# Expert loop reordered on TensorE with PSUM banks of its own; tokens of groups 4 to 15 found by block ends and fetched counts

## The edit

The tokens of groups 4 to 15 are found in two steps. The columns of the running counts are put in the order of the tokens, in 32 blocks of 32, and written to a table in DRAM. Twelve narrow matmuls spread only the block ends; VectorE counts the full blocks (blocks_of_slots), GpSimd fetches for each slot the 32 counts of its block (gather_counts), and VectorE counts within it in groups 1, 2, 4 and 7 of the loop (tokens_in_blocks). The late rank matmuls and the counts on ScalarE go. In the loop, up matmuls and hidden transpose lie in bank 4 (columns 0 to 191 and 256 to 383), down matmuls in bank 5, row transposes in bank 6. The rows' copy to SBUF moves from VectorE to ScalarE. On TensorE the rows of the next group are transposed right behind the up matmuls, and the up matmuls of the next group stand right behind the down matmuls; the third combine comes a group later, so one-hot and parts have three buffers instead of two. The helpers up, transpose_hidden and down hold the matmuls of before.

```diff
+CHUNKS = [(0, 2), (2, 4), (4, 6), (6, 8), (8, 12), (12, 16)]
+chunk_of = lambda g: [g < hi for _, hi in CHUNKS].index(True)
+YB = 3
...
+            sp.wait_ge(cumc_act, 1)
+            sp.wait_ge(cumc_dve, 1)
+            sp.dma_start(cumtab.rearrange("(e a) i -> e (a i)", e=E), cumc[:, :]).then_inc(cumtab_out, 16)
...
             def gather(g):
-                if g % 2 == 0:
-                    pool.wait_ge(tok_ready, g // 2 + 1)
+                pool.wait_ge(tok_ready, chunk_of(g) + 1)
...
-            def later_tokens(g):
-
-                pool.wait_ge(count_act, g + 2)
-                pool.tensor_scalar(tok_n[:, g:g + 2], cnt[:, 1, g:g + 2], 0.5, NTOK / 2, ALU.mult, ALU.add)\
-                    .then_inc(tokn_ready, 1)
-                pool.wait_ge(tokn_ready, g // 2 + 1)
-                pool.tensor_scalar(tok_i[:, g:g + 2], tok_n[:, g:g + 2], NTOK - 1.0, None, ALU.min)\
-                    .then_inc(tok_ready, 1)
-
-            for g in range(NG):
-                if g >= AHEAD and g % 2 == 0:
-                    later_tokens(g)
+            def gather_counts(g):
+
+                if g == AHEAD:
+                    pool.wait_ge(blk_ready, 1)
+                    pool.wait_ge(cumtab_out, 16)
+                n = g - AHEAD
+                pool.indirect_dma_start(out=blk[:, n, :], out_offset=None, in_=cumtab,
+                                        in_offset=bass.IndirectOffsetOnAxis(ap=blk_i[:, n:n + 1], axis=0))\
+                    .then_inc(blk_in[chunk_of(g)], 16)
+
+            gather(0)
+            gather(1)
+            gather_counts(4)
+            gather_counts(5)
+            gather(2)
+            gather(3)
+            gather_counts(6)
+            gather_counts(7)
+            for g in range(4, NG):
                 gather(g)
+                if g + 4 < NG:
+                    gather_counts(g + 4)
...
+            def rows_to_sbuf(g):
+
+                act.wait_ge(xg_ps, g + 1)
+                if g >= 2:
+                    act.wait_ge(up_ps, g - 1)
+                act.activation(xgt[:, g % 2, :, :].rearrange("p k t -> p (k t)"), xg_out, ACT.Copy)\
+                   .then_inc(xg_ready, 1)
+
+            rows_to_sbuf(0)
...
+                act.activation(sil[:, :], up_out[:, 0:F], ACT.Silu).then_inc(sil_ready, 1)
+                if g + 1 < NG:
+                    rows_to_sbuf(g + 1)
...
-                if g + AHEAD < NG:
-
-                    act.wait_ge(spread_ps, HT * (g + AHEAD + 1))
-                    act.wait_ge(count_act, g + AHEAD)
-                    act.activation(junk[:, :, :].rearrange("p h t -> p (h t)"), ps[3][:, :], ACT.Sign,
-                                   bias=slot_c[:, 1:2], scale=-1.0,
-                                   accum_out=cnt[:, 1, g + AHEAD:g + AHEAD + 1]).then_inc(count_act, 1)
+                act.activation(ht[:, g % 2, :], ht_out, ACT.Copy).then_inc(ht_ready, 1)
...
+                for half, tile, r in [(0, b, in_order), (1, b, every), (1, B + b, in_order)]:
+                    mm = pe.matmul(bank(half)[0:E, :].rearrange("e (j a s) -> e j a s", a=B, s=BLK // B),
+                                   sel[:, tile, :], r, start=(b == 0 and tile == b),
...
+            def spread_ends():
+                for g in range(AHEAD, NG):
+                    n = g - AHEAD
+                    mm = pe.matmul(bank(5)[:, BLK * n:BLK * (n + 1)], spread[:, g, :], cumc[:, BLK - 1::BLK],
+                                   start=True, stop=True)
+                mm.then_inc(ends_ps, 1)
+
+            spread_ranks(0)
+            spread_ranks(1)
+            spread_ends()
+            spread_ranks(2)
+            spread_ranks(3)
...
             transpose_rows(0)
-            for g in range(NG + 1):
-                if g < NG:
-                    pe.wait_ge(xg_ready, g + 1)
-                    pe.wait_ge(w13_in[g], 16)
-                    for k in range(KC):
-                        for q in range(EG):
-                            mm = pe.matmul(up_bank[q * CAP:(q + 1) * CAP, 0:2 * F],
-                                           xgt[:, g % 2, k, q * CAP:(q + 1) * CAP], w13_sb[g][:, q, k, :],
-                                           start=(k == 0), stop=(k == KC - 1))
-                    mm.then_inc(up_ps, 1)
-                    if g + AHEAD < NG:
-                        spread_ranks(g + AHEAD)
+            up(0)
+            for g in range(NG):
+                if g + 1 < NG:
+                    transpose_rows(g + 1)
                 if g:
                     combine(g - 1, 0)
-                if g < NG:
-                    pe.wait_ge(hh_ready, g + 1)
-                    if g:
-                        pe.wait_ge(yr_ready, g)
-                    pe.transpose(down_bank[0:F, 0:P], hh[:, :], id32[:, :]).then_inc(ht_ps, 1)
-                if g:
-                    combine(g - 1, 1)
-                if g + 1 < NG:
-                    transpose_rows(g + 1)
-                if g < NG:
-                    pe.wait_ge(ht_ready, g + 1)
-                    pe.wait_ge(w2_in[g], 16)
-                    for q in range(EG):
-                        mm = pe.matmul(down_bank[q * CAP:(q + 1) * CAP, 0:C], ht[:, g % 2, q * CAP:(q + 1) * CAP],
-                                       w2_sb[g % W2S][:, q, :], start=True, stop=True)
-                    mm.then_inc(down_ps, 1)
+                transpose_hidden(g)
                 if g == 0:
                     pe.wait_ge(need_in, 1)
                     pe.matmul(bank(0), zero16[:, :], ones[:, :], start=True, stop=False, skip_group_check=True)
                     reach = [pe.value_load(reach_i[0:1, w:w + 1]) for w in range(2)]
+                if g >= 2:
+                    combine(g - 2, 2)
                 if g:
-                    combine(g - 1, 2)
+                    combine(g - 1, 1)
+                down(g)
+                if g + 1 < NG:
+                    up(g + 1)
+            combine(NG - 2, 2)
+            combine(NG - 1, 0)
+            combine(NG - 1, 1)
+            combine(NG - 1, 2)
 
...
+            def blocks_of_slots():
+
+                dve.wait_ge(ends_ps, 1)
+                dve.wait_ge(slotc_ready, 2)
+                link(dve.tensor_scalar(not_past[:, :, :].rearrange("p g a -> p (g a)"),
+                                       bank(5)[:, 0:BLK * (NG - AHEAD)], slot_c[:, 0:1], None, ALU.is_le))
+                link(dve.tensor_reduce(full[:, :], not_past[:, :, :], AX.X, ALU.add))
+                dve.scalar_tensor_tensor(out=blk_i[:, :], in0=full[:, :], scalar=NBLK - 1.0, in1=first_row[:, :],
+                                         op0=ALU.min, op1=ALU.add).then_inc(blk_ready, 1)
+
+            def tokens_in_blocks(chunk):
+
+                lo, hi = CHUNKS[chunk]
+                n, at_n = hi - lo, slice(lo - AHEAD, hi - AHEAD)
+                dve.wait_ge(blk_in[chunk], 16 * n)
+                link(dve.tensor_scalar(not_past[:, at_n, :], blk[:, at_n, :], slot_c[:, 0:1], None, ALU.is_le))
+                link(dve.tensor_reduce(within[:, 0:n], not_past[:, at_n, :], AX.X, ALU.add))
+                dve.scalar_tensor_tensor(out=tok_n[:, lo:hi], in0=full[:, at_n], scalar=float(BLK), in1=within[:, 0:n],
+                                         op0=ALU.mult, op1=ALU.add).then_inc(tokn_ready, 1)
+                dve.wait_ge(tokn_ready, chunk + 1)
+                dve.tensor_scalar(tok_i[:, lo:hi], tok_n[:, lo:hi], NTOK - 1.0, None, ALU.min).then_inc(tok_ready, 1)
...
                 if g == 1:
+                    blocks_of_slots()
                     token_tiles_needed()
...
-                dve.wait_ge(xg_ps, g + 1)
-                if g >= 2:
-                    dve.wait_ge(up_ps, g - 1)
-                dve.tensor_copy(xgt[:, g % 2, :, :].rearrange("p k t -> p (k t)"), up_bank[:, 0:KC * P])\
-                    .then_inc(xg_ready, 1)
...
+            FIND = {1: 2, 2: 3, 4: 4, 7: 5}
+            take_gates(0)
...
-                    take_rows(g + 1)
+                    take_gates(g + 1)
+                if g in FIND:
+                    tokens_in_blocks(FIND[g])
```

More of the change, by code:

```diff
@@ L62 @@
 ATTN_CONSTS = 2
-MOE_CONSTS = 4 + NT // 2 + NG // 2
+MOE_CONSTS = 5 + NT // 2 + NG // 2
 ALWAYS = 3
@@ L66 @@
 AHEAD = 4
+BLK = 32
+NBLK = B * T // BLK
+CHUNKS = [(0, 2), (2, 4), (4, 6), (6, 8), (8, 12), (12, 16)]
+chunk_of = lambda g: [g < hi for _, hi in CHUNKS].index(True)
+YB = 3
 def misc_schedule():
@@ L123, in build @@
         eq4 = sb("eq4", [P, EG], F32)
-        cnt = sb("cnt", [P, HT, NG], F32)
+        cnt = sb("cnt", [P, HT, AHEAD], F32)
+        first_row = sb("first_row", [P, NG - AHEAD], F32)
+        full = sb("full", [P, NG - AHEAD], F32)
+        within = sb("within", [P, 4], F32)
+        blk_i = sb("blk_i", [P, NG - AHEAD], U32)
+        blk = sb("blk", [P, NG - AHEAD, BLK], BF16)
+        not_past = sb("not_past", [P, NG - AHEAD, BLK], BF16)
         tok_n = sb("tok_n", [P, NG], F32)
@@ L142, in build @@
         xt2 = sb("xt2", [P, KC, T], F32)
```

(150 more changed lines are left out.)

1 line of the change is left out of this document (removed).

## The computation

```python
pos = jnp.arange(R) - starts[e_s]
valid = pos < C                                   # C = 32 slots
xg = jnp.zeros((E, C, D), x.dtype).at[e_s, pos_c].add(jnp.where(valid[:, None], x[tok_s], 0.0))
h = jax.nn.silu(jnp.einsum('ecd,efd->ecf', xg, w1)) * jnp.einsum('ecd,efd->ecf', xg, v1)
y = jnp.einsum('ecf,efd->ecd', h, w2)
yr = y[e_s, pos_c] * jnp.where(valid, w_s, 0.0)[:, None]
return jnp.zeros((T, D), x.dtype).at[tok_s].add(yr)
```

## Where the time went without the edit

| what | value |
|---|---|
| median of 3 runs | 200.21 us (199.26 to 200.35) |
| the profiled execution: time / span | 200.74 us / 199.0 us |
| TensorE busy in the span | 170.2 us, 86% |
| VectorE, ScalarE, GpSimd busy | 64%, 44%, 35% |
| granted TensorE clock, mean | 0.958 |
| expert loop, first to last up matmuls | 129.05 to 187.13 us |

### Its profile

One profiled execution on the slowest core, in us unless ns is written; L12 is line 12 of the kernel. 1 busy time (PEld: TensorE's weight loads), 2 busy tenths in 40 slices (PEclk: granted clock), 3 DMA queues, 4 the chain that ended last, 5 costly groups with the idle time before them and its releaser, 6 DMA issues.

```text
span 199.0 us, 4233 instructions
## 1 busy us (share of the span) xinstructions
PE 170.2 (86%) x1509; PEld 105.2 (53%) x1509; DVE 128.1 (64%) x368; ACT 88.4 (44%) x187; POOL 70.2 (35%) x110
## 2 busy tenths in 40 slices
PE   6699959498599998899899997799999599999960
PEld 2488838244475876577667552245455244654420
DVE  3649812788387897999527727756676446576752
ACT  2124442501655465647694316547456326352210
POOL 1314686250418366449372010714134220321000
PEclk9889999958999999999999999999999979999997
DMA  5998999995823697192195994454676820202005
GB/s 189 299 315 276 215 199 212 216 212 113 282 51 151 218 352 230 19 362 86 47 350 149 321 325 124 112 136 86 179 186 170 236 68 3 69 0 69 0 5 211
DMA packets 16958, 34.06 MB, mean 171 GB/s; under 512 B 2792, under 2 KB 11176, under 8 KB 16936
## 3 DMA queue, kind: packets, MB, share of 16 engines
q1 hardware_dynamic: 16168, 31.14, 54.6%
q0 software_dynamic: 768, 2.62, 5.1%
HBM read 23.92 MB, written 2.36 MB: 132 GB/s over the span
## 4 chain that ended last, share of the span: by engine, by line
PE 44%; DMA 19%; DVE 16%; ACT 8%; SPq 4%; POOL 3%; issue 3%; DVEq 0%; POOLq 0%; ACTq 0%
DMA grow<-xrow,tok_i 8%; PE pair L989 7%; DMA pack<-spl 6%; PE pair L1031 5%; DMA pack<-nmt 4%; PE pair L1052 4%; PE pair L855 4%; PE pair L829 4%; PE pair L724 3%; DVE res L1113 2%; PE pair L803 2%; PE pair L968 2%; DVE nm L1134 2%; PE pair L770 2%; SPq L341 2%
## 5 line engine op out<-in xcount | busy, mean ns | idle before, releaser
L1134 DVE TENSOR_REDUCE nm<-pair 128x2 f32<-128x512 f32 (+1 forms) x48 | 31.8, 686 | 8.6 <-PE pair L770 8.2
L458 POOL TENSOR_SCALAR_AFFINE_SELECT pt<-pt 128x512 f32<-128x512 f32 (+1 forms) x24 | 19.0, 793 | 31.7 <-ACT pt L577 31.5
L577 ACT ACTIVATE pt<-pair 128x1024 f32<-128x1024 f32 x24 | 24.0, 1022 | 10.4 <-PE pair L803 10.1
L989 PE MATMUL pair<-y,onehot 128*128 128x256 bf16 x174 | 27.3, 280 | 0.7 <-DVE y L1317 0.3
L989 PEld LDWEIGHTS pair<-y,onehot 128*128 128x128 bf16 x174 | 14.6, 100 | 15.4 <-issue 13.6
L528 POOL DMA_INDIRECT grow<-xrow,tok_i x16 | 16.0, 999 | 15.4 <-DVE tok_i L1241 9.7
L770 PE MATMUL pair<-pack 96*128 96x256 bf16 (+1 forms) x128 | 20.3, 265 | 0.0
L767 PE MATMUL pair<-causal,id 128*128 128x256 bf16 (+1 forms) x48 | 16.2, 338 | 4.3 <-DVE nm L1134 3.7
L724 PE MATMUL pair<-xnt,w_qk 128*128 128x256 f32 x64 | 16.6, 418 | 3.4 <-ACT xnt L553 3.3
L724 PEld LDWEIGHTS pair<-xnt,w_qk 128*128 128x128 f32 x64 | 13.0, 209 | 6.7 <-ACT xnt L553 4.8
L1313 DVE SCALAR_TENSOR_TENSOR yr<-pair,gate,y 128x256 f32<-128x256 f32 x16 | 7.7, 484 | 13.0 <-ACT y L698 13.0
(11 more groups left out here) (136 smaller groups left out, 312.4 us busy)
## 6 DMA issues: line engine op xcount, KB each, us to landing
w<-in_w SPq DMA_DIRECT2D x16, 768.0 KB, 6.2
w<-in_w SPq DMA_DIRECT2D x16, 384.0 KB, 6.5
pack<-spl SPq DMA_DIRECT2D x16, 256.0 KB
pack<-spl SPq DMA_DIRECT2D x16, 128.0 KB
x_sb<-in_x SPq DMA_DIRECT2D x4, 256.0 KB, 4.3
x_tok<-x_sb SPq DMA_DIRECT2D x32, 32.0 KB
xrow<-rows SPq DMA_DIRECT2D x3, 320.0 KB, 2.7
out<-x_tok SPq DMA_DIRECT2D x3, 256.0 KB, 2.5
```

Source lines behind the costliest of these rows:

```text
L458: pool.affine_select(out=v, in_=v, compare_op=ALU.is_ge, fill=0.0, base=0, pattern=[[0, 4 if j < 2 else 8], [1, P]], channel_multiplier=-1)\
L577: act.activation(pt[:, n % (2 * STP), :], ps[1 + n % 2][:, :], ACT.Exp).then_inc(exp_done, 1)
L989: mm = pe.matmul(bank(t // 2)[:, (t % 2) * C:(t % 2 + 1) * C], onehot[:, g % 2, t * P:(t + 1) * P], y3[:, g % 2, n, :], start=False, stop= ...
L1134: dve.tensor_reduce(nm[:, u % 2, qt, h0:h0 + nh], bank(p % 2).rearrange("q (h k) -> q h k", k=w), AX.X, ALU.max, negate=True).then_inc(max ...
```

## Measured

The edit cost 2.8% of the run time.

The changed kernel took 206.45 us (median of 4 runs, 203.84 to 207.28) beside 200.28 us for the kernel before (4 runs, 199.26 to 203.48). The ratio is 1.028, with a 95% interval of 1.015 to 1.041: slower, and by more than the forecast range allowed. Ratios in this document leave out the executions in a kernel's slow state, so they differ a little from those of the medians.

The account below looks back on a forecast made before the run. TensorE sets the old loop's pace; afterwards VectorE's eviction chain bounds the period and waits on fetched counts return most of the gain. Sum: 200.2 - 6 + 1 + about 5.4 = 200.6 us, range 196.5 to 203.5.

Parts of the forecast that it names:

- loop, without waits on counts: Expert loop: fifteen periods at 3.25 us save 2.4 us, with the stall for rows gone about 6 us.
- ahead of the loop: Preamble: block ends and their reduction stand before two counts on VectorE, adding about 1 us.
- waits on counts: Groups 4 and 7 of the loop: VectorE waits for four fetched counts at once, adding about 5.4 us.
- behind the last up matmuls: End of the kernel: no term of its own; after VectorE resumes, the rest was to end about where it does now.
- That these waits give the gain back: Loop: most of the 6 us saved is given back as VectorE's waits on fetched counts; VectorE resumes at 163.4 us.
- the forecast's 1.25 us steps from 137: GpSimd: each gather costs 0.95 + 0.30 us; eight from about 137 us bring the last count of groups 8 to 11 near 149.
- The forecast's own steps: GpSimd's second round: eight more gathers after tokens near 150 us bring the counts of groups 12 to 15 near 162.5 us.
- up to 1 us for contention: Gathers in the loop: contention, as in the earlier 7.23 us gather, adds up to 1 us more.
- The period: Expert loop: VectorE's eviction chain after down and the product keep it at 3.25 us, above TensorE's 2.87 us.
- From there the rest ends about where it does now: After VectorE resumes at 163.4 us, against about 157 by the periods alone, the remainder ends about as before the change.
- That the kernel ends at 197 us if the fetches queue less: Strongest other side: VectorE waits under 2 us in all and freed TensorE time stands; faster by over 0.5% got 0.35.

## Review

### Why the prediction was wrong

The forecast was 200.6 us, in a range from 196.5 to 203.5 us; the changed kernel took 206.45 us beside 200.28 us for the kernel before, slower by 1.5 to 4.1%. The forecast gave slower its largest chance (0.40), but by 0.4 us, not by 6.

**The main cause** is that the twelve fetches of counts stand among the row gathers in GpSimd's order, from the rows of group 4 on one behind each, and the last of each four (groups 8 to 11, and 12 to 15) is asked for when VectorE is about to need it. VectorE waited 4.7 us for counts in group 4 and 2.2 us in group 7, and TensorE behind it. In a run without the count fetches (with as many rows gathered, but other tokens than the true ones) the loop took 53.0 us instead of 60.0 and the kernel 199.58 us. With all fetches made, only two groups earlier, the loop took 53.1 us and the kernel 198.71 us. Both are at the level of the kernel before, measured beside them (199.01 us). So the waits are 7.0 us of the loop, and they alone make a kernel that would be equal into a slower one.

The terms of the forecast's sum against the profiled executions, in us:

| term | forecast | measured |
|---|---|---|
| loop, without waits on counts | -6 | -5.0 (53.0 for 58.0) |
| ahead of the loop | +1 | +2.6 (0.4 of them ahead of the last selection) |
| waits on counts | +5.4 | +7.0 (60.0 for 53.0) |
| behind the last up matmuls | 0 | +1.1 |
| all | +0.4 | +5.7 |

Every term was off in the same direction; the waits and the start of the loop, 1.6 us each, are the largest steps that failed.

**That these waits give the gain back: right in kind, too small in size.** The forecast had VectorE resume in group 7 at 163.4 us; it resumed at 166.9. Three steps on the way there were late. GpSimd began the rows of group 4 at 138.75 us, not 137, since the loop began later. The eighth gather from there was issued at 147.79 us, where the forecast's 1.25 us steps from 137 give 145.8. VectorE could go on 4.9 us after that, not 3.1. The next eight gathers begin only when VectorE has those counts, and so inherit the delay. (The forecast's own steps bring the second round to 161.9 us, not to 162.5; measured it was 166.0.) The forecast allowed up to 1 us for contention and left it out of its sum; behind the fetch of 147.79 us alone VectorE went on 1.8 us later than it had reckoned. Whether contention made it so is open: the landing of that fetch is not in the trace. On such an instruction, the Trainium skill, Perfetto Trace Analysis, section DMA Instruction — SWDGE (GPSIMD), says that the profiler's end is the end of descriptor generation, not the arrival of the data. The trace agrees: the instruction of 147.79 us shows 0.95 us, and VectorE could go on at 152.7.

**No term for TensorE's clock after a wait, and none was needed.** TensorE stood still for 4.5 us in group 5, and the granted clock was 0.50 (1.2 GHz) from 154.6 to 158.9 us: the down matmuls took 1.08 us instead of 0.64 and the up matmuls 1.51 instead of 0.83. The distance between the up matmuls around this wait was 8.67 us; in the run with earlier fetches the same distance was 3.49. But from 153.96 to 166.05 us the chain of waits runs over GpSimd's gathers and the last count fetch alone, so the slow matmuls lay beside it and made the second wait shorter instead of the kernel longer.

**The period: the limit was named, its size was 0.13 us too low.** The period is the distance from one group's step to the same step of the next group. The forecast said that it would not fall to TensorE's 2.87 us of work but to 3.25 us, because the chain through down, ScalarE's and VectorE's evictions and the next product comes round first. Measured: 3.38 us for 3.41 before. So the reorder gained next to nothing by itself; without count waits the loop was 53.0 us, against 58.0 us before, of which 3.8 were the stall for rows. In a run without count fetches and with the third combine moved ahead of the hidden transpose the period fell to 2.92 us and the kernel to 192.2 us, which shows that the order, not the work, set the 3.38.

**The start of the loop: 1 us forecast, 2.2 us measured.** The reduction of the block ends was seen (0.61 + 0.55 + 0.17 us on VectorE), but not what it does to TensorE: idle for 1.2 us, and at a granted clock of 0.50 from within this pause until 132 us. In a run without count fetches and with the reduction behind the gates of group 0 this stretch was 9.33 us again (9.25 before, 11.47 with the change), and the kernel took 197.04 us instead of the 199.58 us without count fetches alone. How much of it is the clock was not measured by itself.

**"From there the rest ends about where it does now": wrong by 2.2 us.** From VectorE's resuming to the end it took 37.8 us, not 35.6. Of this about 0.9 us are seven periods at 0.13 us more. Another 1.1 us lie behind the last up matmuls, where there was no term at all: they now start earlier against the other engines, so the product after them waits for the evictions of group 14, and nine combine matmuls instead of three stand before the last down matmuls. From up to down it is 3.2 us there (191.67 to 194.89) instead of 2.2 (187.06 to 189.25). That is read from the two traces; no run took it away alone.

**That the kernel ends at 197 us if the fetches queue less: not borne out.** This was the way given to the other side, 1.6% under the kernel before. With the fetches two groups earlier VectorE did not wait for counts at all, and the kernel took 198.71 us, no different from the one before (ratio 1.002, 0.997 to 1.006). In its profile the loop was 4.9 us shorter than before the change, but the later start (2.2 us) and the longer end (1.0 us) took 3.2 of them back, and the rest does not show in the medians (198.71 and 199.01 us).

### What to carry to other kernels

A result that is fetched for use some steps later has to be asked for by the time at which its consumer needs it, not at the nearest free place of the queue: write down for each fetch when it is issued, when it can be in, and when its last member is needed, and follow that through a second round that starts from the first one's result. When work is taken off the busiest engine, lay out one period as a chain over all engines; here 0.54 us less work on TensorE moved the period by 0.03 us, and one combine moved across a wait moved it by 0.46 us. A short step put on one engine ahead of a loop can cost more than its length if the matmul engine idles for it: here 1.3 us on VectorE cost 1.9 us.

### What the runs showed of the hardware

A gather of 128 pieces of 64 bytes cost GpSimd as much as one of 128 rows of 1,280 bytes: 0.947 us beside 0.949 us (medians in the changed kernel), and 0.30 us between two. From issue to landing the rows took up to 5.7 us in the changed kernel, up to 9.2 us in the run with earlier fetches, up to 7.2 us in the kernel before and up to 8.0 us in the run without count fetches: long landings do not need the count fetches. In the run with earlier fetches TensorE's matmuls waited for rows only once, 0.4 us.

TensorE's granted clock fell to 0.50 twice between 120 and 190 us of the changed kernel, each time while TensorE was idle and not at the end of the pause. The first fall came about 0.1 us into the pause from 125.3 to 126.5 us (0.88 from 125.25 to 125.50 us, then 0.50), the second in the pause from 150.1 to 154.6 us (1.00 until 152 us, 0.87 in the microsecond after, then 0.50). In the run without count fetches the same pause of 1.2 us ended at 127.4 us, and the clock stayed at 1.00 until about 129 us and was 0.51 after. So neither the end nor the length of such a pause tells by itself when the clock falls; what else decides it is not shown here.
